# Window attention block: splitting the row maxima by two reductions, and first scores that run ahead in smaller stages

**Profiler page.** How to read it: one execution, slowest core, us unless ns; L and a number is a source line. 1 busy time by engine, 2 the same in 40 slices (tenths; PEclk the granted TensorE clock), 3 DMA queues, 4 the chain that set the end, 5 groups by cost and what they waited for, 6 DMA issues and landing times.

```text
span 220.7 us, 10631 instructions
## 1 busy us (share of the span) xinstructions
PE 195.2 (88%) x4600; PEld 118.7 (54%) x4600; DVE 183.5 (83%) x285; ACT 146.8 (67%) x217; POOL 128.1 (58%) x116
## 2 busy tenths in 40 slices
PE   0789772999999989999999999999989989879884
PEld 0754431666566656666665666567656656453121
DVE  2896966588789899999999999899897888676874
ACT  7465375385877587677857785768546654677883
POOL 7785399135338993889478748934652091520840
PEclk9999997699999999999999999999999999999999
DMA  6925538535433552464345234513550000000323
GB/s 196 253 61 157 148 120 245 156 130 162 133 106 128 155 173 79 141 179 146 101 136 151 68 96 147 162 46 114 184 150 5 6 6 7 4 0 0 135 105 143
DMA packets 24294, 25.57 MB, mean 116 GB/s; under 512 B 3556, under 2 KB 21732, under 8 KB 24164
## 3 DMA queue, kind: packets, MB, share of 16 engines
q1 hardware_dynamic: 23496, 24.16, 35.5%
q10 hardware_dynamic: 752, 0.74, 1.3%
HBM read 16.24 MB, written 8.39 MB: 112 GB/s over the span
## 4 chain that ended last, share of the span: by engine, by line
PE 50%; DVE 21%; SPq 8%; issue 6%; DMA 6%; ACT 5%; POOL 1%; ACTq 1%; DVEq 0%
DVE negm L526 9%; PE pav L963 9%; PE ps L928 8%; SPq L212 7%; PE ps L943 6%; PE ps L914 4%; PE pch L1076 3%; PE ps L890 3%; PE ps L980 3%; DMA k_rows<-slots 3%; DVE m_parts L534 3%; PE pch L1064 2%; DMA X<-x_tok 2%; PE pch L1070 2%; PE pq L877 2%
## 5 line engine op out<-in xcount | busy, mean ns | idle before, releaser
L742 ACT ACTIVATE prob<-ps 128x1024 f32<-128x1024 f32 x64 | 65.5, 1023 | 39.8 <-PE ps L943 39.6
L526 DVE TENSOR_REDUCE negm<-ps 128x8 f32<-128x1024 f32 x64 | 77.6, 1216 | 12.9 <-PE ps L914 12.5
L380 POOL TENSOR_TENSOR rstd<-var,neghalf 128x16 f32<-128x16 f32 x16 | 47.4, 2963 | 15.0 <-DVE var L493 14.1
L963 PE MATMUL pav<-prob,va 128*32 128x128 f32 x1024 | 42.1, 280 | 0.0
L928 PE MATMUL ps<-rel_j,id_b 96*32 96x512 bf16 x512 | 40.6, 384 | 1.4 <-DVE negm L526 0.7
L943 PEld LDWEIGHTS ps<-q_rows,k_rows 64*64 64x64 bf16 x1024 | 16.5, 106 | 27.7 <-issue 27.2
L963 PEld LDWEIGHTS pav<-prob,va 128*32 128x32 f32 x1024 | 25.0, 110 | 8.2 <-ACT prob L742 4.9
L890 PE MATMUL ps<-rel_i,ident_b 64*64 64x512 bf16 x256 | 25.6, 389 | 3.9 <-DVE negm L526 3.5
L943 PE MATMUL ps<-q_rows,k_rows 64*64 64x128 bf16 x1024 | 27.0, 223 | 0.4 <-DMA q_rows<-m_rows 0.4
L914 PEld LDWEIGHTS ps<-k_rows,q_rows 64*64 64x64 bf16 x1024 | 22.4, 109 | 7.8 <-issue 1.2
L914 PE MATMUL ps<-k_rows,q_rows 64*64 64x128 bf16 x1024 | 25.7, 219 | 0.5 <-DMA k_rows<-slots 0.4
(11 more groups left out here) (135 smaller groups left out, 332.1 us busy)
## 6 DMA issues: line engine op xcount, KB each, us to landing
slots<-parts SPq DMA_DIRECT2D x21, 256.0 KB, 2.5
q_rows<-slots SPq DMA_DIRECT2D x42, 128.0 KB
k_rows<-slots SPq DMA_DIRECT2D x40, 128.0 KB
X<-x_tok SPq DMA_DIRECT2D x8, 256.0 KB, 4.2
y_tok<-res SPq DMA_DIRECT2D x7, 256.0 KB, 2.0
q_rows<-m_rows SPq DMA_DIRECT2D x32, 8.0 KB
bias_parts<-rel_parts SPq DMA_DIRECT2D x3, 128.0 KB
slots<-parts SPq DMA_DIRECT2D x3, 128.0 KB, 3.6
```

Source lines behind the costliest of these rows:

```text
L380: pool.tensor_tensor(rstd[:, i, :], var[:, i, :], neghalf[:], ALU.pow).then_inc(rstd_done[i], 1)
L526: dve.tensor_reduce(dst, first_home(j)[:].rearrange("p (a u n) -> p a u n", u=2, n=TOK), AX.X, ALU.max, negate=True).then_inc(max_done, 1)
L742: act.activation(prob[:, j % NPROB, :], ps2[:], ACT.Exp).then_inc(exp_done, 1)
L963: mm = pe.matmul(pav[32 * h:32 * (h + 1), 128 * (j % 4):128 * (j % 4 + 1)], va[:, b % 2, at:at + 32], prob[:, j % NPROB, src:src + 128], s ...
```

**Starting point.**

| | before |
|---|---|
| time, median of three | 222.87 us |
| profiled execution, time / span | 222.47 us / 220.7 us |
| busy: TensorE, VectorE, ScalarE, GpSimd | 195.2, 183.5, 146.8, 128.1 us |
| row maxima (line 526), 64 times | 77.6 us, 1216 ns each |
| cast and subtraction of `split_max` (lines 534, 536), 32 times each | 13.6 us and 15.6 us, 424 and 488 ns each |
| 92.0 to 102.7 us: busy TensorE, VectorE, GpSimd | 10.60, 10.16, 9.37 us |
| 102.7 to 113.0 us: busy TensorE, VectorE, GpSimd | 9.71, 10.09, 6.25 us |
| 36 to 42 us: granted TensorE clock | 0.50 |

**Reference program.**

```python
y = _layernorm(x, g1, b1)
y = jnp.roll(y, (-SH, -SW), axis=(1, 2))
# ... cut into windows of N = 128 tokens: xw is (B * NWIN, N, DIM)
qkv = (xw @ qkv_w + qkv_b).reshape(B * NWIN, N, 3, HEADS, HD).transpose(2, 0, 3, 1, 4)
q, k, v = qkv[0] * SCALE, qkv[1], qkv[2]
attn = jnp.einsum('bhid,bhjd->bhij', q, k) + bias[None]
attn = attn.reshape(B, NWIN, HEADS, N, N) + mask[None, :, None]
attn = jax.nn.softmax(attn.reshape(B * NWIN, HEADS, N, N), axis=-1)
o = jnp.einsum('bhij,bhjd->bhid', attn, v)
o = o.transpose(0, 2, 1, 3).reshape(B * NWIN, N, DIM) @ proj_w + proj_b
# ... windows and roll undone
x = x + o
z = _layernorm(x, g2, b2)
z = jax.nn.gelu(z @ fc1_w + fc1_b, approximate=False) @ fc2_w + fc2_b
return x + z
```

**Patch.** The row maxima are written as fp32 straight into `m_parts`. The high part is no longer a rounded bf16 copy: it is the upper 16 bits of the fp32 value, read in place as bf16 with a stride of two. One reduction over an axis of length one negates that high part, and a second one over an axis of length two adds it to the full value, which gives the rest. The transposing matmul reads the upper halves of both. Apart from that, the first scores are four steps ahead up to step 4, and steps 5 to 7 put theirs earlier within the step, until from step 7 on they are five ahead. In steps 2 and 4 the matmul that turns the maxima, and the copy of its result, come at the end of the step; in step 6 the matmul comes after the second bias.

```diff
-        negm = sb("negm", [128, 2, 16])
-        m_parts = sb("m_parts", [128, 2, 32], bf16)
+        m_parts = sb("m_parts", [128, 2, 2, 32])
...
-        def ahead(p):
-            if p < 2:
-                return range(p + LEAD, p + LEAD + 1 + (p == 1))
-            return range(p + LEAD + 1, min(p + LEAD + 2, PAIRS))
+        def max_part(k, t):
+            return m_parts[:, k % 2, 0].rearrange("p (e t i) -> p e t i", e=2, t=2)[:, :, t]
+
+        def less_high(k):
+            return m_parts[:, k % 2, 1].rearrange("p (e t i) -> p e t i", e=2, t=2)[:, :, 0]
+
+        def max_halves(k):
+            return m_parts[:, k % 2, 0].bitcast(bf16)[:, 1::2]
+
+        def first_scores(p, place):
+            if place == "end":
+                return () if p in (5, 6) else range(p + LEAD + (p > 6), min(p + LEAD + 1 + (p > 6), PAIRS))
+            return {(5, "scores"): (9,), (6, "bias"): (10,), (7, "values"): (11,)}.get((p, place), ())
+
+        def first_maxima(p):
+            return [j for place in ("values", "bias", "scores", "end") for j in first_scores(p, place)]
+
+        def late_rows(p):
+            return p in (2, 4)
...
             def row_max(j):
                 k = j // 2
                 dve.wait_ge(s1_done, j + 1)
-                dst = negm[:, k % 2].rearrange("p (a g) -> p a g", g=NG)[:, :, 2 * (j % 2):2 * (j % 2) + 2]
+                if j % 2 == 0:
+                    after(dve, mT_done, k - 1)
+                dst = max_part(k, 0).rearrange("p e (a g) -> p e a g", g=NG)[:, :, :, 2 * (j % 2):2 * (j % 2) + 2]
...
             def split_max(k):
                 dve.wait_ge(max_done, 2 * k + 2)
-                after(dve, mT_done, k - 1)
-                hi, mid = (m_parts[:, k % 2, :].rearrange("p (e t i) -> p e t i", e=2, t=2)[:, :, t] for t in range(2))
-                full = negm[:, k % 2].rearrange("p (e i) -> p e i", e=2)
-                dve.tensor_copy(hi, full).then_inc(mhi_done, 1)
+                high = max_halves(k).rearrange("p (e t i) -> p e t i", e=2, t=2)[:, :, 0].unsqueeze(3)
+                dve.tensor_reduce(less_high(k), high, AX.X, ALU.max, negate=True).then_inc(mhi_done, 1)
                 dve.wait_ge(mhi_done, k + 1)
-                dve.tensor_tensor(mid, full, hi, ALU.subtract).then_inc(mmid_done, 1)
+                both = m_parts[:, k % 2].rearrange("p u (e t i) -> p e t i u", e=2, t=2)[:, :, 0]
+                dve.tensor_reduce(max_part(k, 1), both, AX.X, ALU.add).then_inc(mmid_done, 1)
...
-                for j in ahead(p):
+                for j in first_maxima(p):
                     row_max(j)
...
-                if p % 2 == 0 and 0 <= (p + 2) // 2 < GROUPS:
+                if p % 2 == 0 and 0 <= (p + 2) // 2 < GROUPS and not late_rows(p):
                     max_rows((p + 2) // 2)
                 if 0 <= p < PAIRS:
                     exponential(p)
+                if late_rows(p):
+                    max_rows((p + 2) // 2)
...
-                pe.matmul(Q1[0:32, 0:TOK], m_parts[:, k % 2, :], ident_b[:], start=True, stop=True).then_inc(mT_done, 1)
+                pe.matmul(Q1[0:32, 0:TOK], max_halves(k), ident_b[:], start=True, stop=True).then_inc(mT_done, 1)
...
+                def first_ahead(place):
+                    for j in first_scores(p, place) if p >= 0 else ():
+                        bias_s1(j)
+                        scores_s1(j)
+
...
-                if p > 0 and p % 2 == 0 and (p + 2) // 2 < GROUPS:
+                if p > 6 and p % 2 == 0 and (p + 2) // 2 < GROUPS:
                     transpose_max((p + 2) // 2)
+                first_ahead("values")
...
+                first_ahead("bias")
                 if 0 <= p < PAIRS:
                     bias_s2(p)
-                if p in (-2, 0):
+                if p in (-2, 0, 6):
                     transpose_max((p + 2) // 2)
...
+                first_ahead("scores")
                 if 0 <= p < PAIRS:
                     scores_s2(p)
...
-                for j in ahead(p) if p >= 0 else ():
-                    bias_s1(j)
-                    scores_s1(j)
+                first_ahead("end")
+                if late_rows(p):
+                    transpose_max((p + 2) // 2)
```

**Effect.** Faster: a run takes 2.8% less time than it did.

The changed kernel takes 216.84 us in the median of four runs (216.33 to 220.20), against 222.75 us for the kernel before, four runs on the same chip: the ratio is 0.972, with a 95% interval of 0.968 to 0.976. Ratios in this document leave disturbed executions out, here that of 220.20 us, the medians don't, so the two can differ a little. The profiled execution took 217.23 us, with a span of 215.4 us; VectorE was busy for 167.8 us where it was 183.5 us, TensorE for 194.3 us (195.2 us before).

What follows compares the result with a forecast made beforehand. VectorE was taken to set about every second half image, TensorE right behind. Savings of 4.0, 1.5 and 1.7 us make 7.2, less 1 us for gathers, entered as 6.1: 222.9 - 6.1 = 216.8 us, range 213.5 to 220.5.

Steps and rivals of the forecast that it cites:

- What VectorE saves: All 64 small VectorE instructions: if the new reductions don't stretch, at 0.18 us each, VectorE does 17.7 us less.
- TensorE takes over: Middle of the kernel: TensorE limits the gain to four steps in 9.3 us against 10.3, 4.0 us over four images.
- the even spread: Middle of the kernel: the same gain of some 1.0 us in each of four images.
- The start: At 37 us, in the stretch at half clock: cast and subtraction bare on the chain, 0.79 + 1.09 us, saving 1.5 us.
- zero for the new order: Early steps: the reordering that spreads the scores and sends the maxima later was counted as saving nothing.
- the way to a slower kernel: About 225 us, chance 0.07: second scores wait for their rows with TensorE at half clock, and the new reductions stretch.
- The end: At 180 us: cast and subtraction bare on the chain, 0.88 + 1.22 us, saving 1.7 us.
- What the gathers take back: Around 60 and 163 us: row gathers stand on the chain and don't shrink, so 1 us comes off the gain.

**Why the prediction was right, and where some of its terms were not.**

**The main cause.** A cast and a subtraction on VectorE were made into two reductions, and the reductions don't wait for GpSimd. In the kernel before, 24 of the 64 small instructions started within a GpSimd operation on 512 columns, ended 0.02 to 0.04 us after it and took 22.2 us together, where the undisturbed ones take 0.18 us each. After, all 64 lie between 169 and 190 ns, the 42 that start inside such an operation too. With a copy and a subtraction in place of the reductions and all else as changed, the kernel took 222.27 us (ratio 0.9995 to the kernel before, 0.996 to 1.003); with the reductions and the old order of the steps 216.66 us (ratio 0.965, 0.958 to 0.972, or 0.974 by the medians); with the new order alone 222.72 us (ratio 1.0007). So the kind of instruction is the whole of the measured 0.972.

By the Trainium skill ("SBUF — State Buffer", section "Who interferes with whom"), VectorE shares one pair of SBUF ports with GpSimd; a cast that runs in a two-port mode can block on it, and so can an instruction with two SBUF inputs beside a GpSimd instruction that reads SBUF, while `tensor_reduce` on trn2 never does. By that rule, the trace agrees on the 512-column operations: 1176 and 1211 ns at the longest for the cast and the subtraction, 190 ns for the reductions. It differs on GpSimd's `rstd` operation on 16 columns, of 2.90 us, which also reads SBUF: a subtraction inside it kept its 0.17 us. In which mode the cast runs, no run here shows.

**What VectorE saves.** The prediction took 17.7 us off VectorE. The durations fell from 29.2 us to 11.4 us (32 x 170 ns + 32 x 186 ns), by 17.8 us; the busy time fell by 15.7 us, from 183.5 to 167.8 us. Right.

**Why not all of it reaches the end.** The prediction said that TensorE takes over and saves 1.0 us an image for four images, 4.0 us. The exponentials of steps 16 to 48, four images, are 82.14 us apart before and 78.15 us after: 3.99 us. TensorE did take over: between 112 and 132 us it has no idle time left after the change. But the even spread was wrong, and that the sum fits so closely is luck: the four images gained 1.40, 0.82, 1.64 and 0.13 us. In the last of them TensorE had set the pace before already, and there was little to gain; in the second TensorE waits for a gather of k rows, and 0.69 us of its lead go between the exponentials of steps 26 and 28. So an image in which VectorE had set the pace was worth about 1.5 us and not 1.0, and three of the four were such images. From step 12 to 16 another 0.62 us came, and from step 48 to 56 another 1.03 us, for which the prediction had no term.

**The start was mis-sized.** At 37 us cast and subtraction (0.79 and 1.09 us) stood bare on the chain, and the prediction took 1.5 us for them and zero for the new order. In the profiled execution of the changed kernel the exponential of step 12 starts 1.36 us later than before. With the reductions and the old order it starts 0.78 us earlier from step 5 to step 11 and 1.09 us earlier at step 12, so the term was too large even where the order stays. With the new order, TensorE waited 1.8 us for the rows of maxima by DMA (0.4 us before), and from 42 to 52 us its granted clock was 0.66 in the mean. This is a part of what the prediction named as the way to a slower kernel; the reductions didn't stretch. At step 12 the two profiled executions with reductions, new order and old, lie 2.45 us apart. That is not a fixed price: in the profiled execution with the new order alone the clock stayed at 1.00 and step 12 came 1.03 us earlier than before; with the changed kernel and two further reductions behind each split it stayed at 1.00 as well, and step 12 came 0.74 us earlier. Executions of the changed kernel at a mean clock of 1.00, 0.991 and 0.984 took 216.46, 216.33 and 217.23 us.

**The end was mis-sized.** 0.88 + 1.22 us of cast and subtraction at 180 us were to give 1.7 us. Between the exponentials of steps 57 and 58 there were 3.35 us before and 2.40 us after: 0.95 us, since TensorE's own work takes the rest: after the change the chain between them runs through matmuls alone.

**What the gathers take back.** Forecast as 1 us. TensorE's waits for k rows rose from 0.4 to 1.6 us, over three gathers. Right in size, and it is contained in the step times given here.

In the profiled executions, 1.36 us lost by step 12, then 0.62, 3.99, 1.03 and 0.95 us gained, make 5.23 us at step 58; the spans differ by 5.3 us and the medians by 5.9 us. So the total of 216.8 us came out because the loss at the start and the smaller gain at the end were made up by images that gained without a term of their own. The mechanism was right; that the total fits to a tenth is luck. The forecast's own sum has a slip besides: 7.2 less 1 is 6.2 us and not 6.1, a tenth that changes nothing.

**What stays open.** With three further reductions behind each split VectorE was as busy as before the change (183.9 us), its parts weren't delayed, and the kernel took 220.07 us, ratio 0.987 (0.981 to 0.992). With two it took 218.66 us behind the split and 218.28 us ahead of it (0.983 and 0.982). So VectorE's time makes up about half of the gain by these ratios, and nearly two thirds by the profiled executions: from step 12 to step 58 the kernel with three gains 2.40 us on the kernel before, the changed kernel 6.59. A later arrival of the parts makes up nothing that shows. An even 0.8 us at every pair may cost less than waits of up to 1.2 us at some pairs, where both engines are full; that wasn't tried, and what makes up the rest stays open.

**What to carry to other kernels.**

When a short VectorE instruction has a median far below its mean, set its long cases beside GpSimd's timeline: if they end with GpSimd's operations, another kind of instruction for the same arithmetic, here a reduction over an axis of one or two, can take the wait away. Price the gain by the engine that takes over, over stretches where it already sets the pace alone, and not by the busy time saved: here 15.7 us of VectorE became 5.9 us of time. Order and layout changes that travel with such an edit should be run alone; here they were worth nothing within 0.4%.

**What the runs showed of the hardware that was not expected.**

Not every GpSimd operation holds VectorE up. In the kernel before, the `rstd` operation on 16 columns takes 2.90 us, and a cast and a subtraction that start inside it keep their 0.17 us:

```profile
25.40 2.90 POOL L380 TENSOR_TENSOR rstd<-var,neghalf 128x16 f32<-128x16 f32 x1 [4.67 <-DVE var L493]
```

```profile
27.61 0.17 DVE L534 CAST m_parts<-negm 128x16 bf16<-128x16 f32 x1
27.82 0.17 DVE L536 TENSOR_TENSOR m_parts<-negm,m_parts 128x16 bf16<-128x16 f32 x1
```

Six of the 64 start inside such an operation, and none takes more than 0.20 us. The 24 that did wait stood behind operations on 512 columns, which take 1.05 to 1.29 us. What GpSimd does with SBUF in the 2.90 us, the trace doesn't show.

A stretch at half clock can be removed with little or no gain. In the windows from 34 to 52 us the granted clock was 0.58 and 0.99 in the profiled execution of the kernel before, and 1.00 in both with the new order alone. There step 12 came 1.03 us earlier, but the lead was lost when TensorE waited 0.92 us for k rows at 83 us, and the time was the same (222.72 us, ratio 1.0007). With a copy and a subtraction in the new layout and order, also at 1.00, the profiled execution kept its 1.01 us to step 58, and yet the kernel's time was the same (222.27 us, ratio 0.9995, 0.996 to 1.003).
